# The second mixture of experts: from eight dense experts to tokens sorted into 23 tiles

## The edit

The last module is rewritten; the five before it stay. After the logits, DVE and PE work out for each of the 2048 pairs of token and chosen expert its row in a sorted order, in which each expert's rows begin on a multiple of 128: at most 23 tiles of 128 rows, each owned by one expert. Ranks come from products with a triangular matrix and with ones, and the inverse order from 16 one-hot matrices (`place`) with 16 products for the rows and 16 for the shares. The normed tokens are written to a DRAM tensor; for each tile POOL gathers 128 rows by an indirect DMA, PE transposes them, ACT copies them to SBUF, PE makes gate and up in plain float32 (eight 128x128 products), ACT and DVE make the activations, PE makes down (four 128x128 products), DVE scales, and POOL scatters the rows to DRAM by a second indirect DMA. DVE copies the tile's gate and up weights (128x1024) from `wall` to a fixed place, at an address that it loads into a register; PE loads the owner into a register too and reads the down weights from `wall` directly. All eight experts' weights (6 MB) are loaded once, from the end of the fourth module on. At the end SP waits for all scatters, loads four blocks of 256 KB back, and DVE adds them to x. The high and low parts and their ACT, DVE and POOL work are gone, and so is the spreading of the choice between the steps.

```diff
+ROUTED = 2 * B * T
+TILES = (ROUTED + E * (P - 1)) // P
+GB, YB = 4, 4
...
+        tokens = nc.dram_tensor("tokens", (NQ * P, D), F32).ap()
+        routed = nc.dram_tensor("routed", (ROUTED + TILES * P, D), F32).ap()
...
-        fw = sb("fw", [P, 2, 3 * I1])
-        fwh = sb("fwh", [P, 2, 3 * I1], F32R)
-        fwl = sb("fwl", [P, 2, 3 * I1], F32R)
-        sg = sb("sg", [P, 2, T])
-        fa = probT
...
+        wall = sb("wall", [P, E, 3 * I1])
+        wt = sb("wt", [P, 2, 2 * I1])
+        xg = sb("xg", [P, GB, D])
+        xgT = sb("xgT", [P, 2, P])
+        sg = sb("sg", [P, 2, NI * P])
+        fa = sb("fa", [P, 2, NI, P])
+        yt = sb("yt", [P, YB, D])
+        back = sb("back", [P, B, 2, NC, D])
...
-                for b in both:
-                    sp.wait_ge(x_ready[b], 4)
+                sp.wait_ge(s_on[1], 1)
                 for e in range(E):
-                    if e >= 2:
-                        sp.wait_ge(f_wl, parts_before(e - 1))
-                    if e == 2:
-                        sp.wait_ge(f_y, B)
-                    sp.dma_start(fw[:, e % 2, 0:2 * I1], d["fgu"][:, e]).then_inc(d_f[e % 2], 16)
-                    sp.dma_start(fw[:, e % 2, 2 * I1:], d["fdn"][:, e]).then_inc(d_f[e % 2], 16)
+                    sp.dma_start(wall[:, e, 0:2 * I1], d["fgu"][:, e]).then_inc(d_f, 16)
+                    sp.dma_start(wall[:, e, 2 * I1:], d["fdn"][:, e]).then_inc(d_f, 16)
+                for i in range(YB):
+                    sp.wait_ge(d_y[i], 16 * ((TILES - 1 - i) // YB + 1))
+                for b in both:
+                    for k in range(2):
+                        at = (k * B + b) * T
+                        sp.dma_start(back[:, b, k], routed[at:at + T].rearrange("(c p) d -> p c d", p=P)).then_inc(d_back[b], 16)
...
-                for n_ in range(SPLIT0, SPLIT1):
...
+                pool.dma_start(tokens.rearrange("(q p) d -> p q d", p=P), xn[:, :, :, :].rearrange("p b c d -> p (b c) d")).then_inc(d_tok, 16)
+                pool.wait_ge(d_tok, 16)
+                pool.wait_ge(f_rows, after("f_rows"))
+
+                def fetch(k):
+                    if k >= GB:
+                        pool.wait_ge(t_t, k - GB + 1)
+                    pool.indirect_dma_start(xg[:, k % GB], None, tokens[:, :],
+                                            bass.IndirectOffsetOnAxis(ap=from_row[:, k:k + 1], axis=0)).then_inc(d_g[k % GB], 16)
+
+                for k in range(GB):
+                    fetch(k)
+                for k in range(TILES):
+                    if k + GB < TILES:
+                        fetch(k + GB)
+                    pool.wait_ge(t_ye, k + 1)
+                    pool.indirect_dma_start(routed[:, :], bass.IndirectOffsetOnAxis(ap=to_row[:, k:k + 1], axis=0),
+                                            yt[:, k % YB], None).then_inc(d_y[k % YB], 16)
...
+                act.wait_ge(f_bs, after("f_bs"))
+                act.activation(other[:, :], second[:, :], ACT.Exp).then_inc(f_eb, 1)
+
+                def turned_tokens(k):
+                    act.wait_ge(t_t, k + 1)
+                    if k >= 2:
+                        act.wait_ge(t_u, k - 1)
+                    act.activation(xgT[:, k % 2], ps[:, 6 + k % 2, 0:P], ACT.Copy).then_inc(t_xt, 1)
+
+                turned_tokens(0)
+                for k in range(TILES):
+                    if k + 1 < TILES:
+                        turned_tokens(k + 1)
+                    act.wait_ge(t_g, k + 1)
+                    if k >= 2:
+                        act.wait_ge(t_a, k - 1)
+                    act.activation(sg[:, k % 2], ps[:, 2 * (k % 2)], ACT.Silu).then_inc(t_s, 1)
...
+                equal(lg_)
+                lower_equal()
+                rank_of()
+                chosen().then_inc(f_sel, 1)
+
+                for k in range(2):
+                    last = dve.tensor_scalar(ranked[:, k], rank_, float(k), None, ALU.is_equal)
+                link(last)
+                link(dve.tensor_tensor(slotted[:, 1], lg_, ranked[:, 1], ALU.mult))
+                dve.tensor_reduce(top, lg_, AX.X, ALU.max)
+                link(dve.tensor_reduce(second[:, :], slotted[:, 1], AX.X, ALU.add))
+                dve.tensor_tensor(second[:, :], second[:, :], top, ALU.subtract).then_inc(f_bs, 1)
+
+                dve.wait_ge(f_tot, after("f_tot"))
...
+                dve.wait_ge(f_pos, after("f_pos"))
+                link(dve.scalar_tensor_tensor(lg_, each(first[:, :]), float(P), ps[:, 7, 0:NQ * E].rearrange("p (q e) -> p q e", e=E),
+                                              ALU.mult, ALU.add))
+                link(dve.tensor_tensor(slotted[:, :, :, :], ranked[:, :, :, :],
+                                       lg_.unsqueeze(1).broadcast_to([P, 2, NQ, E]), ALU.mult))
+                link(dve.tensor_reduce(sorted_[:, :], slotted_, AX.X, ALU.add))
...
+                link(dve.tensor_tensor(where[:, :, :], over_tiles(sorted_[:, :]), over_tokens(C["tiles"]), ALU.is_equal))
+                dve.tensor_tensor(mine[:, 0], where[:, :, :], over_tiles(value[:, :]), ALU.mult).then_inc(f_mine, 1)
+                for i in range(2 * NQ):
+                    dve.tensor_scalar(place[:, i], C["count"], inside[:, i:i + 1], None, ALU.is_equal).then_inc(f_put, 1)
+
...
+                dve.tensor_copy(owner[:, :], owner_f[:, :]).then_inc(f_own, 1)
+                dve.wait_ge(f_own, after("f_own"))
+
+                dve.wait_ge(f_row, after("f_row"))
+                link(dve.tensor_tensor(to_row[:, :], ps[:, 6, 0:TILES], C["spare"], ALU.add))
+                dve.tensor_scalar(from_row[:, :], to_row[:, :], NQ * P - 1, None, ALU.bitwise_and).then_inc(f_rows, 1)
+
+                dve.wait_ge(f_eb, after("f_eb"))
...
+                dve.tensor_tensor(mine[:, 1], where[:, :, :], over_tiles(shares[:, :, :].rearrange("p k q -> p (k q)")),
+                                  ALU.mult).then_inc(f_part, 1)
+
+                def first_weights(k):
+                    if k == 0:
+                        dve.wait_ge(d_f, 32 * E)
+                    if k >= 2:
+                        dve.wait_ge(t_u, k - 1)
+                    e = dve.value_load(owner[0:1, k:k + 1], min_val=0, max_val=E - 1)
+                    dve.tensor_copy(wt[:, k % 2, 0:2 * I1], wall[:, bass.ds(e, 1), 0:2 * I1].rearrange("p e n -> p (e n)"))\
+                        .then_inc(t_w1, 1)
+
+                def shared(k):
+                    dve.wait_ge(t_y, k + 1)
+                    if k >= YB:
+                        dve.wait_ge(d_y[k % YB], 16 * (k // YB))
+                    dve.tensor_scalar(yt[:, k % YB], ps[:, 4 + k % 2, 0:D], share[:, k:k + 1], None, ALU.mult).then_inc(t_ye, 1)
+
+                first_weights(0)
+                first_weights(1)
+                dve.wait_ge(f_parts, after("f_parts"))
+                dve.tensor_copy(share[:, :], ps[:, 7, 0:TILES]).then_inc(f_share, 1)
+                dve.wait_ge(f_share, after("f_share"))
+                for k in range(TILES):
+                    dve.wait_ge(t_s, k + 1)
+                    dve.wait_ge(t_u, k + 1)
+                    if k >= 2:
+                        dve.wait_ge(t_y, k - 1)
+                    dve.tensor_tensor(fa[:, k % 2].rearrange("p i t -> p (i t)"), sg[:, k % 2], ps[:, 2 * (k % 2) + 1],
+                                      ALU.mult).then_inc(t_a, 1)
+                    if k + 2 < TILES:
+                        first_weights(k + 2)
+                    if k:
+                        shared(k - 1)
+                shared(TILES - 1)
+                for b in both:
+                    dve.wait_ge(d_back[b], 32)
+                    xs = x[:, b]
+                    link(dve.tensor_tensor(xs, xs, back[:, b, 0], ALU.add))
+                    dve.tensor_tensor(xs, xs, back[:, b, 1], ALU.add).then_inc(x_ready[b], 1)
...
+                pe.wait_ge(f_sel, after("f_sel"))
+                sel_rows = sel[:, :, :, :].rearrange("p b c e -> p (b c) e")
+                for q in range(NQ):
+                    last = pe.matmul(ps[:, 5, 0:E], ones[:, :], sel_rows[:, q], start=(q == 0), stop=(q == NQ - 1))
+                last.then_inc(f_tot, 1)
+                pos = ps[:, 7, 0:NQ * E].rearrange("p (q e) -> p q e", e=E)
+                pe.matmul(pos, C["earlier"], sel_rows, start=True, stop=False)
+                for q in range(NQ - 1):
+                    last = pe.matmul(pos[:, q + 1:], ones[:, :], sel_rows[:, q:q + 1].broadcast_to([P, NQ - 1 - q, E]),
+                                     start=False, stop=(q == NQ - 2))
+                last.then_inc(f_pos, 1)
+                pe.wait_ge(f_mine, after("f_mine"))
+                for i in range(2 * NQ):
+                    pe.wait_ge(f_put, i + 1)
+                    last = pe.matmul(ps[:, 6, 0:TILES], place[:, i], mine[:, 0, i], start=(i == 0), stop=(i == 2 * NQ - 1))
+                last.then_inc(f_row, 1)
+                pe.wait_ge(f_part, after("f_part"))
+                for i in range(2 * NQ):
```

(227 more changed lines are left out.)

65 lines of the change are left out of this document (15 added, 50 removed).

## The program it belongs to

```python
confidences = jax.nn.sigmoid(jnp.einsum('bsh,eh->bse', x, conf_w) + conf_b)
bids = confidences * wealth
top_bids, selected_experts = jax.lax.top_k(bids, 2)
routing_weights = jax.nn.softmax(top_bids, axis=-1)
combine = jnp.sum(jax.nn.one_hot(selected_experts, E) * routing_weights[..., None], axis=2)
def ffn(gw, uw, dw):
    g = jnp.einsum('bsh,ih->bsi', x, gw)
    u = jnp.einsum('bsh,ih->bsi', x, uw)
    return jnp.einsum('bsi,hi->bsh', jax.nn.silu(g) * u, dw)
expert_out = jax.vmap(ffn)(gate_w, up_w, down_w)
output = jnp.einsum('ebsh,bse->bsh', expert_out, combine)
x = x + output
```

## The kernel as it stood

| what | value |
|---|---|
| time, median of 3 runs (lowest to highest) | 446.5 us (446.41 to 450.61) |
| the profiled execution's own time | 449.3 us |
| its span | 447.5 us |
| PE busy | 419.6 us (94%) |
| PE weight loads | 318.2 us (71%) |
| DVE busy | 322.2 us (72%) |
| ACT busy | 243.2 us (54%) |
| POOL busy | 169.9 us (38%) |
| first product of the last module's experts | 289.21 us from the start |

### One profiled run, no edit

One profiled execution on the slowest core, in us unless ns is written; L12 is line 12 of the kernel. 1 busy time (PEld: TensorE's weight loads), 2 busy tenths in 40 slices (PEclk: granted clock), 3 DMA queues, 4 the chain that ended last, 5 costly groups with the idle time before them and its releaser, 6 DMA issues. The chain is left out here.

```text
span 447.5 us, 8385 instructions
## 1 busy us (share of the span) xinstructions
PE 419.6 (94%) x3119; PEld 318.2 (71%) x3119; DVE 322.2 (72%) x638; ACT 243.2 (54%) x568; POOL 169.9 (38%) x172
## 2 busy tenths in 40 slices
PE   7998899789999899999999987998999999999996
PEld 4693677568885588878788854676777777777786
DVE  5857689774646788888988877773896676766733
ACT  2521567418203488998888922354555566455630
POOL 4217999520002795223000016200555556645600
PEclk9999599988999989999999999999999999999999
DMA  7100000000000664000000003000420220200001
GB/s 253 63 1 1 0 3 1 1 1 1 1 0 19 155 147 106 2 1 4 0 3 2 1 6 137 1 0 0 144 70 1 71 70 2 72 0 1 0 1 48
DMA packets 8201, 15.59 MB, mean 35 GB/s; under 512 B 1376, under 2 KB 3936, under 8 KB 8032
## 3 DMA queue, kind: packets, MB, share of 16 engines
q1 hardware_dynamic: 8016, 14.64, 11.2%
q10 hardware_dynamic: 144, 0.41, 0.3%
HBM read 9.80 MB, written 0.52 MB: 23 GB/s over the span
## 5 line engine op out<-in xcount | busy, mean ns | idle before, releaser
L422 POOL TENSOR_TENSOR fal<-probT,fah 128x512 fp32r<-128x512 f32 x48 | 63.3, 1318 | 75.8 <-ACT fah L550 75.8
L510 ACT ACTIVATE probT<-ps,snm 128x512 f32<-128x512 f32 (+3 forms) x128 | 66.2, 528 | 14.7 <-DVE snm L826 14.6
L565 ACT ACTIVATE sg<-ps 128x512 f32<-128x512 f32 x64 | 38.1, 596 | 62.4 <-PE ps L261 62.2
L259 PE MATMUL ps<-xnTh,fwh 128*128 128x512 f32 x128 | 54.6, 427 | 0.8 <-DVE probT L926 0.2
L924 DVE TENSOR_TENSOR probT<-sg,ps 128x512 f32<-128x512 f32 x48 | 32.9, 685 | 30.5 <-ACT sg L565 27.8
L1229 PE MATMUL ps<-khead,reps 96*128 96x368 f32 (+4 forms) x224 | 51.2, 328 | 3.3 <-POOL khead L395 1.0
L326 POOL TENSOR_SCALAR vare<-mv 128x4 f32<-128x4 f32 x12 | 2.7, 228 | 135.3 <-DVE mv L589 135.2
L826 DVE TENSOR_REDUCE snm<-ps 128x2 f32<-128x512 f32 (+2 forms) x64 | 51.3, 822 | 1.7
L261 PE MATMUL ps<-xnTh,fwl 128*128 128x512 f32 x128 | 51.1, 399 | 0.0
L260 PE MATMUL ps<-xnTl,fwh 128*128 128x512 f32 x128 | 51.1, 399 | 0.0
L1229 PEld LDWEIGHTS ps<-khead,reps 96*128 96x128 f32 x224 | 38.5, 198 | 11.8 <-issue 5.8
(11 more groups left out here) (213 smaller groups left out, 868.2 us busy)
## 6 DMA issues: line engine op xcount, KB each, us to landing
fw<-in_fgu SPq DMA_DIRECT2D x8, 512.0 KB, 3.8
reps<-qhigh SPq DMA_DIRECT2D x16, 128.0 KB, 2.4
fw<-in_fdn SPq DMA_DIRECT2D x8, 256.0 KB, 4.1
w<-in_w SPq DMA_DIRECT2D x1, 1024.0 KB, 8.9
kreps<-xnTh SPq DMA_DIRECT2D x16, 64.0 KB, 2.0
reps<-qlow SPq DMA_DIRECT2D x8, 128.0 KB, 2.4
wts<-in_wts SPq DMA_DIRECT2D x1, 520.0 KB, 7.2
x<-in_x SPq DMA_DIRECT2D x2, 256.0 KB, 3.2
```

The source lines that it names most:

```text
L259: pe.matmul(dst, lh, rh, start=start, stop=False)
L422: pool.tensor_tensor(fal[:, k % 2, i], fa[:, k % 2, i], fah[:, k % 2, i].bitcast(F32), ALU.subtract).then_inc(f_al, 1)
L510: last = act.activation(sprob[:, par, j, at:at + w], ps[:, 2 * par + j, at:at + w], ACT.Exp, bias=snm[:, par, m + j:m + j + 1], accum_out= ...
L565: act.activation(sg[:, n_ % 2], ps[:, 2 * (n_ % 2)], ACT.Silu).then_inc(f_s, 1)
```

## Timing with the edit

New time over old: 0.9116, so faster.

The kernel takes 407.86 us (median; 406.9 to 410.16), against 447.03 before (the 446.5 further up is the median of three of its four runs): a ratio of 0.9116, with a 95% interval of 0.9054 to 0.9178. Faster by 9%, and the median is the predicted one almost to the digit; the terms of the sum are not.

What follows compares the result with a forecast made beforehand. PE was taken to bound the last module before and its tiles after; logits' end 289 + sort 15 + gather 3.5 + tiles 87 + end 11 = 406, with a little for the first tile 408 us, range 386 to 438.

Steps and rivals of the forecast that it cites:

- The cause, which the forecast named: Last module: PE bounds it before, and after does the same arithmetic for 23 x 128 rows instead of 8 x 1024.
- The lead-in: Between the logits' end and the first gate product: choice, sort, gather and first transpose, put at 20.5 us.
- the tiles: The experts' products in the last module: 23 pieces of 128 rows at 3.8 us each, 87 us.
- The tile: One group of 128 rows: 2.9 us of PE work plus 0.9 us for register load and indirect DMAs, 3.8 us.
- The 2.9 us worked out for PE's twelve products and the transpose: Per 128 rows: 12 products, two instructions each at 0.114 us, 2.7 us, and a transpose of some 0.17 us.
- the 0.9 us added for the register load and POOL's DMAs: Per 128 rows: unpriced allowance for PE's register load ahead of down and POOL's two indirect DMAs together.
- The sort: After the logits: choosing experts and ordering rows, formerly hidden between the steps, now exposed for 15 us in all.
- DVE's passes: Within choice and sort: five of 0.69 us on 512 columns, some 15 small and 16 one-hot matrices of 0.25 each.
- the exposed PE products: PE's products standing in the row during choice and sort; counted within its 15 us, with no size of their own.
- From the indices to the first tile: After the sort: one gather, at least 2.2 us, put at 3.5, plus a little for the start; 5.5 us together.
- The end: After the experts' products: a scatter, the load back, two additions and the store, 11 us.
- The weights: All experts' 6 MB, loaded from near 262 us in 25 us at 253 GB/s, ending before the sort; cost nothing.

## Afterwards

### Why the prediction was right, and which of its terms were not

**The cause, which the forecast named, holds: PE does far fewer rows.** Sorting the tokens leaves 23 x 128 = 2,944 rows of the experts' products instead of 8 x 1,024 = 8,192. The experts' stage fell from 154.5 us to 66.5. With the tile count alone set to 64, the rows of before, the new kernel took 530.1 us, 18.5% longer than the old, so neither plain float32 nor the dropped high and low parts is what won: by the runs a tile of 128 rows costs 2.79 to 2.94 us, 64 of them 187 us, 1.21 times the old stage. Of the 88 us gained, 37.7 go to a lead-in, the choice, the sort and the first gather between the logits and the first gate product, which the old kernel hid between its steps, and 9.3 to a longer end (13.1 us against 3.8); with 0.9 us of an earlier start that leaves the 41.9 us between the spans of the two profiles.

**The time came out as forecast, 407.9 against 408 us, because two errors cancelled.** The lead-in was put at 20.5 us and took 37.7, 17.2 us more; the tiles were put at 87 us and took 66.5, 20.5 less. So the match to the digit is luck; that the kernel is faster is not, as it follows from the rows.

- **The tile, 3.8 us forecast, 2.79 measured.** The 2.9 us worked out for PE's twelve products and the transpose was close. The step that failed was the 0.9 us added for the register load and POOL's DMAs, which no row priced: over 23 tiles it comes to 20.7 us, the size of the error. Both are covered: ahead of the down products PE shows no gap for its register load, as products issued before are still running, and the copy of the down weights by ACT instead, the form without a register on PE, gave 408.25 us, the same. POOL's gather and scatter take 1.07 and 0.99 us and run beside PE. Without the up products, when PE had 8 of 25 instructions less, the tiles shortened by 4.5 us only, to 2.70 us each, and PE waited for gathers: the bound passes to POOL just below 2.8 us.
- **The sort, 15 us forecast, 23.4 measured from the logits to the gather's indices.** DVE's passes were priced well (0.69 us on 512 columns, 0.20 per one-hot matrix). The failed step was "the exposed PE products", mis-sized: the DVE passes that the forecast lists come to 11.2 us, which leaves 3.8 for PE's products, and 14.0 us of them, 3.6 of counts, 3.4 of ranks and 7.0 of rows, stand on the chain nearly whole, and at half the clock that the logits had before. The granted clock was 1.00 (2.4 GHz) until 284 us and 0.50 (1.2 GHz) from 286 to 322, where PE waits 5.5 us for the choice, 3.4 for the first one-hot matrix and 1.6 for the shares, with small products between; it had fallen ahead of these waits, as the logits began. With filler products, whose results nobody reads, in those waits the same products took 1.95, 1.80 and 3.72 us while the clock was up, and the lead-in 32.5 us; right behind the products for the rows the clock fell again.
- **From the indices to the first tile, 5.5 us forecast with the gather, 14.3 measured.** The gather was not what it waited for: issued at 312.5 us, it needs 2.4 to 3.8. Overlooked were two things in PE's own order ahead of the first transpose: the 16 products for the shares (7.0 us) and 20 filler products (5.7 us), which the old kernel has in other places. Taking these fillers away brought the first tile 5.5 us forward and slowed the tiles by 3.0 us, as they then raised the clock themselves: 404.7 us.
- **The end, 11 us forecast, 13.1 measured**: the scaling and POOL's scatter (1 us to issue, 2.2 to land), four loads issued one after the other in 2.0 us and landing in 3.7, the additions, the store. **The weights, forecast to be free, were**: 6 MB had landed by 279 us, 47 us before the first gate product.

The Trainium skill (TensorE: Matmul & The Clock Gate, "HAM oscillation — how this bites in real kernels") tells of a kernel whose waits between short groups of products put the engine back to the lower clock again and again. The trace agrees in part: the clock stayed at 0.50 through waits of 5.5 and 3.4 us, and with fillers in these two waits it was 1.00 from 291 to 304 us. But it had fallen before the first of these waits, and it held at 0.50 from 313 to 320 us too, where PE is shown busy all the time. What made it fall between 284 and 286 us no run isolates.

What else stays open: how far the lead-in would fall with the share products behind the first tile and the clock held up through the sort; neither was tried.

### What to carry to other kernels

Sorting by expert pays by the rows that it takes from the bounding engine, and that part can be read from the pitch of one tile's instructions; what decides the rest is the lead-in, where short products stand in a row between waits, at whatever clock the engine has by then. Price such a chain with the products at half speed, and list everything that stands in the engine's own order ahead of the first useful tile, the fillers too. A register load or a copy for a changing address need not be weighed against each other while the engine that does it has work queued: look whether the instruction before it is still running.

### What the runs showed of the hardware

- A register load on PE cost nothing that shows behind queued products (2.79 us from tile to tile with it, 2.80 with a copy by ACT in its place), but not alone: ahead of the last tile's down products, when nothing else was in PE's order, PE stood idle for 0.69 us; with the weights copied by ACT that idle time was gone.
- The granted clock can fall while PE is shown busy: with fillers put into the waits of the sort it was 1.00 from 301 to 304 us and 0.55 from 304 to 308, with PE busy in all of both stretches, first on products of 23 columns, then on six fillers and on such products again.
- POOL is taken for 1.07 us by an indirect gather of 128 rows of 512 bytes and for 0.99 us by a scatter, and they land 2.6 and 2.3 us after issue. The Trainium skill (DMA: Bandwidth & Descriptors, "Anatomy of one DMA — SWDGE (gpsimd) path") has a fixed part of about 2.0 us per DMA plus the bytes at 436 GB/s. By it an estimate for 64 KB is 2.15 us, and the medians of the trace lie 0.15 to 0.45 above.
